# Constants on TensorE ahead of the first products, the early totals in another bank, and a new order of loads and work

**Profiler page.** The page is one execution under the profiler, slowest core; times in us unless marked ns, Lnnn a source line. Parts: engine busy times, 40 slices in busy tenths (PEclk is TensorE's granted clock), DMA queues, the critical chain, the costliest instruction groups (busy, mean ns, idle before and its releaser), DMA issues.

```text
span 257.9 us, 4692 instructions; the slowest of 8 cores (249.8 to 257.9 us)
## 1 busy us (share of the span) xinstructions
PE 237.7 (92%) x1618; PEld 143.7 (56%) x1618; DVE 210.8 (82%) x382; ACT 169.4 (66%) x291; POOL 130.6 (51%) x227
## 2 busy tenths in 40 slices
PE   0473899999999999999999999999999999999994
PEld 0353789999798765444343444444444444444594
DVE  0598479999989998799699996777994488999984
ACT  1026147958796999968797799944955563966341
POOL 2330022445803228429396429654169899649940
PEclk9999579999999999999999999999999999999999
DMA  5999979991048529996889997899885000017955
GB/s 132 250 236 325 257 226 262 319 324 53 27 138 253 239 51 222 360 345 170 265 304 213 186 290 288 152 234 273 281 223 224 0 3 0 1 42 211 310 213 206
DMA packets 17447, 52.28 MB, mean 203 GB/s; under 512 B 2192, under 2 KB 2832, under 8 KB 17424
## 3 DMA queue, kind: packets, MB, share of 16 engines
q1 hardware_dynamic: 17424, 51.99, 67.8%
HBM read 47.78 MB, written 4.19 MB: 202 GB/s over the span
## 4 chain that ended last, share of the span: by engine, by line
PE 88%; DMA 7%; SPq 3%; DVE 0%; issue 0%; ACT 0%; DVEq 0%
PE z L1445 21%; PE z L1447 21%; PE z L1448 21%; DMA w_raw<-w_t 7%; PE hb L1333 6%; PE tp L1313 5%; PE hb L1335 3%; PE red L1404 3%; PE z L1456 1%; PE z L1458 1%; PE z L1457 1%; SPq L312 1%; PE hb L1381 1%; PE red L1345 1%; SPq L331 1%; PE z L1345 0%
## 5 line engine op out<-in xcount | busy, mean ns | idle before, releaser
L1448 PE MATMUL z<-yt_hi,w_lo 128*128 128x512 f16 (+2 forms) x320 | 103.8, 334 | 0.0
L1447 PE MATMUL z<-yt_lo,w_hi 128*128 128x512 f16 (+2 forms) x320 | 103.8, 334 | 0.0
L1445 PE MATMUL z<-yt_hi,w_hi 128*128 128x512 f16 (+2 forms) x320 | 102.9, 334 | 0.0
L549 POOL TENSOR_TENSOR xo<-xo 128x1024 f32<-128x1024 f32 x16 | 38.4, 2422 | 25.2 <-DVE xo L1085 12.6
L516 POOL TENSOR_SCALAR ve<-mv 128x2 f32<-128x2 f32 (+1 forms) x20 | 9.0, 448 | 74.9 <-DVE mv L924 58.9
L1445 PEld LDWEIGHTS z<-yt_hi,w_hi 128*128 128x128 f16 x320 | 31.0, 99 | 26.7 <-issue 2.5
L1448 PEld LDWEIGHTS z<-yt_hi,w_lo 128*128 128x128 f16 x320 | 31.3, 98 | 25.3
L1447 PEld LDWEIGHTS z<-yt_lo,w_hi 128*128 128x128 f16 x320 | 31.3, 98 | 24.1
L921 DVE BATCH_NORM_STATS2 bn<-xo 128x6 f32<-128x512 f32 x50 | 31.7, 677 | 13.8 <-DMA xo<-x_nat 13.6
L688 ACT ACTIVATE yt_hi<-tp 128x512 f16<-128x512 f32 x32 | 18.1, 595 | 23.6 <-PE tp L1313 23.4
L921 DVE BATCH_NORM_STATS2 bn<-xr 128x6 f32<-128x512 f32 x50 | 31.6, 674 | 0.0
(11 more groups left out here) (148 smaller groups left out, 382.3 us busy)
## 6 DMA issues: line engine op xcount, KB each, us to landing
xo<-x_nat SPq DMA_DIRECT2D x32, 512.0 KB, 8.4
xr<-x_nat SPq DMA_DIRECT2D x32, 512.0 KB, 9.5
w_raw<-w_t SPq DMA_DIRECT2D x16, 512.0 KB, 9.6
xr<-x_t SPq DMA_DIRECT2D x16, 256.0 KB, 4.9
out_t<-xo SPq DMA_DIRECT2D x15, 256.0 KB, 2.8
g<-a_t SPq DMA_DIRECT2D x2, 512.0 KB, 11.5
b_pre<-lora_b SPq DMA_DIRECT2D x1, 320.0 KB, 7.8
b_pre<-lora_b SPq DMA_DIRECT2D x1, 192.0 KB, 15.1
```

The source lines that it names most:

```text
L549: q.tensor_tensor(second, second, first, ALU.add).then_inc(s_fold, 1)
L1445: mm(out, w_hi[:, w, ks], yt_hi[:, k, cols], start=(k == 0 and (start == 0 or f == GROUPS - 1)), stop=False)
L1447: mm(out, w_hi[:, w, ks], yt_lo[:, k, cols], start=False, stop=False)
L1448: mm(out, w_lo[:, w, ks], yt_hi[:, k, cols], start=False, stop=False)
```

**Starting point.**

- time before, median of 3: 260.34 us (259.61 to 262.22)
- the profiled execution's own time: 259.72 us
- span of its slowest core (core 4): 257.9 us
- spans of the eight cores: 249.8 to 257.9 us
- TensorE busy on core 4: 237.7 us, 92%
- VectorE busy: 210.8 us, 82%
- ScalarE busy: 169.4 us, 66%
- GpSimd busy: 130.6 us, 51%
- chain that ended last: TensorE 88%, DMA 7%, the DMA queue's engine 3%

**Task.**

```python
def reference(x, W_base, b_base, W_router, b_router, lora_A, lora_B):   # x (2, 2048, 2048)
    xn = _layernorm(x, axis=-1)
    s = attention(xn)      # scores over the batch of two: softmax(q q^T / sqrt(c)) q, added to xn
    g = _silu(ffn(xn))
    return x + s * g

def attention(x):
    q = jnp.transpose(x, (2, 0, 1))
    scores = jnp.einsum('lnc,lmc->lnm', q, q) / c ** 0.5
    return x + jnp.transpose(jnp.einsum('lnm,lmc->lnc', softmax(scores), q), (1, 2, 0))

def ffn(x):                # 8 experts of rank 16
    base_out = jnp.einsum('bsd,od->bso', x, W_base) + b_base
    weights = sparsemax(jnp.einsum('bsd,ed->bse', x, W_router) + b_router)
    h = jnp.einsum('bsd,edr->bser', x, lora_A)
    return base_out + jnp.einsum('bser,bse,ero->bso', h, weights, lora_B)
```

**Patch.**

- Constants on TensorE: before, 16 when the first tile's statistics are there, then 6 and 3 between transposes. After, 10 when the first half of the first tile has landed, 12 when its second half has, 10 and 8 when its statistics are there, 21 in short runs once the identity is there, and then 3 ahead of `gram(0, 0)`, four runs of 3 about `total(0)`, and 3 after `gram(1, 0)`. They write bank z0.
- The totals of A, the router and the first two blocks are written into the bank `red` instead of `hb`, the bank of `hidden`; so `hidden(0)` no longer waits for the first block's scale. `gram` of block 1 moves to a part of z1.
- `total(0)` stands right after `gram(0, 1)`, ahead of two transposes; `hidden(0)` stands ahead of `gram(1, 0)`.
- Loads: both halves of the first block of weights ahead of `load_own(2)`, and `load_vectors` late; the remaining loads, stores and the orders of all engines are permuted in many places.

```diff
-        sums = hb[:, 2 * AUG:CH]
 ...
-            return z[1] if b is None else (z[2], red)[b]
+            return z[1][:, 0:2 * P] if b is None else (z[2][:, 0:P], z[1][:, 2 * P:3 * P])[b]
+        def sums(first, last):
+            return (red if first < 2 + 3 * GRAMS else hb[:, 2 * AUG:CH])[:, first:last]
 ...
             load_own(0)
             load_rest(0)
-            load_vectors()
             load_own(1)
             load_rest(1)
+            load_a(0)
             load_a(1)
-            load_a(0)
+            load_b(0)
+            load_w(0, 1)
             load_w(0, 0)
             load_own(2)
-            load_b(0)
-            load_w(0, 1)
 ...
             def bank_read():
                 if hiddens:
                     pe.wait_ge(s_hraw, hiddens)
-                if totals:
-                    pe.wait_ge(s_scale, totals)
+                if late_totals:
+                    pe.wait_ge(s_scale, 1 + GRAMS + late_totals)
 ...
-            def warm(n):
+            def warm(n, *ready):
+                if ready:
+                    pe.wait_ge(*ready)
                 for _ in range(n):
-                    mm(red[:, 0:2 * P], warm_f16[:, 0:P], warm_f16[:, :], start=True, stop=True)
+                    mm(z[0][:, 0:2 * P], warm_f16[:, 0:P], warm_f16[:, :], start=True, stop=True)
 ...
-            pe.wait_ge(s_const, CONST)
+            pe.wait_ge(s_const, 2)
+            warm(10, s_xo[0], 16)
+            warm(12, s_xr[0], 16)
+            warm(10, s_mv, 1)
+            warm(8)
             pe.wait_ge(s_ident, 1)
-            pe.wait_ge(s_mv, 1)
-            warm(16)
+            warm(4)
+            warm(4)
+            warm(4)
+            warm(3)
+            warm(3)
+            warm(3)
             transposes(0, 0)
-            warm(6)
             transposes(0, 1)
             transposes(0, 2)
-            warm(3)
             gram_aug(0)
             gram_aug(1)
             total_aug()
             transposes(0, 3)
             transposes(1, 0)
             transposes(1, 1)
+            warm(3)
             gram(0, 0)
             gram(0, 1)
+            warm(3)
+            warm(3)
+            total(0)
+            warm(3)
+            warm(3)
             transposes(1, 2)
             transposes(1, 3)
+            hidden(0)
             gram(1, 0)
-            total(0)
-            hidden(0)
+            warm(3)
             base(0, 0, 4, tile=0, part="high")
 ...
```

On VectorE the first block's norm and scale also move ahead, before the last parts of A:

```diff
             tile_lo(1, 0)
             aug_lo(0)
+            gram_sum(0)
             aug_lo(1)
+            block_scale(0)
             aug_lo(2)
-            gram_sum(0)
             aug_lo(3)
-            block_scale(0)
```

More of the change, by code:

```diff
@@ L379, in _ @@
+            load_own(4)
+            load_w(2, 0)
+            load_w(2, 1)
             load_rest(4)
[L380 to L383, removed]
+            load_rest(5)
+            load_own(8)
             load_own(5)
             load_own(9)
+            load_w(3, 0)
+            load_own(6)
             load_rest(6)
-            load_rest(5)
             load_own(7)
-            load_w(3, 0)
+            load_rest(7)
+            load_rest(9)
@@ L390, in _ @@
+            load_own(10)
+            load_b(1)
             load_w(3, 1)
[L391 to L395, removed]
             load_rest(8)
             load_rest(10)
-            load_rest(9)
+            load_w(4, 0)
+            load_own(13)
+            load_rest(11)
+            load_own(12)
             load_own(11)
-            load_own(10)
-            load_own(12)
-            load_rest(11)
             load_rest(12)
+            load_w(4, 1)
@@ L404, in _ @@
             load_own(14)
+            load_own(15)
             load_rest(13)
-            load_w(4, 0)
-            load_w(4, 1)
             load_rest(14)
-            load_own(15)
             load_rest(15)
-            load_own(17)
-            load_rest(17)
             load_own(16)
             load_rest(16)
+            load_rest(17)
+            load_own(17)
+            load_rest(19)
             load_rest(18)
+            load_rest(20)
             load_own(18)
-            load_rest(20)
+            load_rest(21)
@@ L418, in _ @@
             load_own(19)
-            load_rest(19)
+            load_own(20)
             load_own(21)
-            load_own(20)
-            load_rest(21)
+            load_rest(22)
             load_own(22)
-            load_own(23)
-            load_rest(22)
             load_w(5, 0)
             load_rest(23)
-            load_own(24)
             load_rest(24)
+            load_rest(25)
+            load_own(23)
             load_own(25)
@@ L432, in _ @@
             load_w(5, 1)
-            load_rest(25)
+            load_own(24)
+            load_own(26)
             load_rest(27)
-            load_w(6, 1)
-            load_own(26)
             load_own(27)
             load_own(29)
+            load_w(6, 1)
+            load_own(28)
+            load_rest(28)
+            load_rest(31)
+            load_xt(0)
+            load_w(6, 0)
             load_rest(29)
-            load_rest(28)
             load_own(30)
-            load_own(28)
             load_rest(30)
             load_own(31)
-            load_rest(31)
-            load_w(6, 0)
+            load_w(7, 1)
             load_xt(1)
-            load_xt(2)
-            load_w(7, 0)
-            load_xt(7)
-            load_xt(6)
[L452 to L463, removed]
+            load_xt(8)
+            load_w(7, 0)
+            load_xt(3)
+            load_xt(5)
+            load_xt(7)
+            load_xt(9)
+            load_xt(2)
+            load_xt(4)
+            load_xt(10)
+            load_xt(11)
+            store(2)
+            store(1)
+            load_xt(6)
             load_xt(12)
             load_xt(14)
-            store(2)
+            store(4)
+            load_xt(13)
+            load_xt(15)
             store(0)
+            store(9)
             store(8)
-            load_xt(15)
-            load_xt(13)
+            store(5)
+            store(7)
+            store(12)
+            store(3)
+            store(11)
+            store(13)
             store(10)
             store(6)
-            store(9)
-            store(7)
-            store(12)
             store(14)
-            store(5)
-            store(13)
-            store(11)
             store(15, 0)
@@ L598, in _ @@
             put_together(5)
+            add_x(0)
             put_together(6)
             put_together(7)
+            add_x(1)
             put_together(8)
             put_together(9)
-            add_x(0)
-            add_x(1)
+            put_together(10)
             add_x(2)
@@ L769, in _ @@
             tile_hi(2, 2)
+            tile_hi(2, 3)
+            hidden_out(1)
             squares(2, 1)
-            tile_hi(2, 3)
             normalise(3)
@@ L776, in _ @@
             normalise(4)
+            weights_hi(2, 0)
+            tile_hi(3, 3)
+            tile_hi(4, 0)
+            diff_squared(0)
+            weights_hi(2, 1)
+            diff_squared(1)
             hidden_out(2)
-            tile_hi(3, 3)
-            squares(3, 0)
-            tile_hi(4, 0)
             tile_hi(4, 1)
-            diff_squared(0)
-            diff_squared(1)
             tile_hi(4, 2)
@@ L800, in _ @@
             tile_hi(6, 3)
+            squares(3, 0)
+            hidden_out(5)
             squares(3, 1)
-            normalise(7)
-            hidden_out(5)
             tile_hi(7, 0)
             tile_hi(7, 1)
+            tile_hi(7, 2)
             gate(0)
@@ L843, in _ @@
             entry0(10)
+            squares(5, 0)
             row_sums(23)
-            row_squares(23)
             diff_squared(8)
             diff_squared(9)
+            row_squares(23)
+            squares(5, 1)
             diff_squared(10)
-            squares(5, 0)
-            squares(5, 1)
             entry0(11)
+            gate(6)
             row_sums(25)
+            diff_squared(11)
             row_squares(25)
-            diff_squared(11)
-            gate(6)
             weights_hi(5, 0)
@@ L859, in _ @@
             entry0(13)
+            row_sums(28)
             gate(7)
+            diff_squared(12)
+            diff_squared(13)
+            row_squares(28)
             gate(8)
-            row_sums(28)
-            row_squares(28)
-            diff_squared(12)
             squares(6, 0)
-            diff_squared(13)
             entry0(14)
             entry0(15)
+            diff_squared(14)
+            gate(9)
             squares(6, 1)
-            diff_squared(14)
             diff_squared(15)
@@ L883, in _ @@
             other_parts(3)
+            weights_hi(7, 0)
+            weights_hi(7, 1)
+            other_parts(4)
+            other_parts(5)
             gate(11)
[L885 to L888, removed]
+            gate(12)
             other_parts(6)
@@ L897, in _ @@
             other_parts(12)
+            gate(13)
             other_parts(13)
@@ L1134, in _ @@
```

(148 more changed lines are left out.)

88 lines of the change are left out of this document (39 added, 49 removed).

**Estimate beforehand.** The prediction took the slowest core's TensorE to bound the kernel: start of real work plus fixed work. Start 5.3 us earlier, less 1 us returned: 260.3 less about 4.3 gives 256.0 us, range 253.2 to 259.3.

**After the run.** New time over old: 0.9938, so faster.

The changed kernel takes 258.29 us (median of 15 runs, 257.11 at best) against 260.41 us for the kernel before (15 runs): ratio 0.9938, 95% interval 0.9914 to 0.9962. By the ratio that is 0.6% faster, where 1.7% had been forecast. Five of the 15 executions of the changed kernel ran with a lower clock on some cores (284 to 302 us; the median without them is 257.7 us), and such executions, which every kernel has, are in the two medians above but not in the ratios and times that follow, and two such cores of one profiled execution are not read either. The profiled execution of the changed kernel took 258.29 us with a span of 256.5 us on its slowest core, now core 1.

What follows compares the result with a forecast made beforehand.

Steps and rivals of the forecast that it cites:

- The earlier start: Slowest core's start: weights near 24.3 us, hidden product at 27 to 30, first base products about 30.5 instead of 35.8.
- The clock: TensorE before the first hidden product: idle 3 us instead of 4.7 should leave the clock up, 2.0 us of the gain.
- The early constants in the shadow of the loads: TensorE's constants at the start: they end near 15 us, while the loads are still under way.
- The end as the start plus a fixed amount of work, less 1 us: Slowest core's TensorE, gapless from 31 us: start 5.3 us earlier, less 1 us, ends about 4.3 us earlier.
- The term that was put at 1 us: Taken off the gain for constants on the path (some 0.3 us) and VectorE, 18.98 of 20 us busy from 40 to 60.
- The rival in the prediction: TensorE, ahead, meets late tiles, splits and weights; the clock falls in new gaps: 263 us; slower by over 1% 0.07.
- The quick core as evidence: Core 3, at full clock, ends at 250.3 us: taken to bear out that the slow start sets the slowest core apart.

**Why the prediction was wrong: the start came as forecast, but what stands behind it was not a fixed amount of work.**

**What caused the outcome.** On the slowest core the first base product comes at 30.6 us instead of 35.8, and from there to the end it takes 3.8 us longer than before (225.9 instead of 222.1); the rest, 1.4 us, is the gain. About 1 us of the 3.8 is a stand of TensorE on every core at the fourth total (the sum of squares of the block of weights number 3, from which its scale is made). The rest comes from loads of x that land too late for a TensorE that is 5 us ahead and for the new orders of work: against the quickest core of the same execution about 2.2 us are lost at the third reduction (the third group of sums over pairs of x tiles) and 0.6 us ahead of it and behind it. With 6.8 of the 52 MB that the DMA queue moves left out and every instruction kept, seven of eight cores needed 190.6 to 190.8 us from the first reduction to the end, instead of 190.7 to 193.6, and the time was 256.1 to 257.5 us.

**The earlier start: right in size, in part by luck.** 30.5 us had been forecast for the first base product, 29.5 to 31.2 us came on the eight cores. The first block of weights had been put at 24.3 us and had landed by 21.3 us, 4.9 us earlier than before where 2 had been forecast. The wait for it, put at 3 us, was none. What the weights gave beyond the forecast went on the way: the 61 constants end at 16.3 us, the transposes and A's products follow them, and TensorE stands 1.3 and 1.2 us for VectorE's sums of the diagonals. The first hidden product, freed from the scale, began at 27.0 us, the early end of what had been forecast, and lasted 2.8 us instead of 4.8, the 2.0 us that had been laid to the clock; the gram of block 1 and three constants follow it to 30.6 us.

**The clock: right.** Before, TensorE stood 4.66 us until 26.18 us and its granted clock from 26 to 30 us was 0.50, the 1.2 GHz level; after, it is 1.00 there and 0.999 or more as a mean on every core. The Trainium skill ("TensorE: Matmul & The Clock Gate", Part 1) says that a gate halves the array's clock after TensorE has stood idle; the trace of the kernel before agrees, with 0.50 behind the 4.66 us. With the constants of before the clock fell on two of the six cores read, so the new ones do hold it up. But they are not what made the slow cores quicker: with the constants of before, two slow cores whose clock fell to 0.69 and 0.64 on average from 24 to 28 us still had their first base products at 30.0 and 30.7 us, and the weights had landed by 21.4 us on all eight cores, against up to 26.1 us before. The new order of the loads, the bank and the orders around the first total are what is left to give the gain; they were not tried one by one.

**The early constants in the shadow of the loads: wrong, and it cost the quick cores.** Their end had been put at 15 us. The 61 constants end at 16.3 us on the slowest core, the transposes follow without a gap, and the chain of waits runs through them. With the constants of before, the first transposes came at 12.7 to 14.4 us instead of 15.2 to 16.9, and the cores that kept the clock had their first base products at 27.5 to 28.4 us. Over the change the quickest core went from 249.8 to 252.6 us.

**The end as the start plus a fixed amount of work, less 1 us: this is the step that failed.** The prediction took it that what stands behind the first base products would take as long as before, and took off 1 us for a busy VectorE. It held in the kernel before, where the time from the first reduction to the end is 189.7 to 190.3 us on every core, early or late. It did not hold once the late cores started early. The term that was put at 1 us measured 3.8 us, in two parts:

- The stand at the fourth total, 0.8 us of idle time in the waits and 1.0 us more between two starts than usual. The page names no engine for it ("issue"). The total waits until ScalarE has copied the seventh hidden product out of the bank; the new order of TensorE puts the products that the first two gates need behind that hidden product, and ScalarE has the gates ahead of the copy: 1.28 us of table load and 1.45 us of gates. With the copy ahead of the gates the stand was gone on all eight cores. The Trainium skill ("ScalarE: Activation LUTs", What ACT_TABLE_LOAD costs) gives 1283 ns for the load of a table, 1.28 us in the trace, and about 1380 ns more for a drain at every switch; none shows here, as the gate begins 1.29 us after the load's start. With the total moved behind six more blocks of base products instead, a stand of the same size came at the next hidden product and 0.8 us more at the mixed transposes.
- The landing of x. The changed kernel's chain on its slowest core, in order (start, us, what):

```profile
88.77 2.37 POOL xo L552
91.14 0.02 issue
91.16 14.95 DMA xo<-x_nat
...
118.27 5.62 POOL xo L552 x2
123.89 0.04 issue
123.93 1.05 PE red L1408 x4
```

GpSimd's fold of a pair (its adding up) frees a place at 91.1 us, the load into it lands 15 us later, VectorE makes the statistics, GpSimd the factors and the fold, and the third reduction, which TensorE reaches at 121.3 us, gets its second half at 123.9, 2.2 us later than where nothing holds it. On this core VectorE stands for these loads:

```profile
102.28 1.29 DVE L924 BATCH_NORM_STATS2 bn<-xo 128x6 f32<-128x512 f32 x2 [1.06 <-DMA xo<-x_nat]
106.20 1.28 DVE L924 BATCH_NORM_STATS2 bn<-xo 128x6 f32<-128x512 f32 x2 [2.63 <-DMA xo<-x_nat]
```

On core 2 of the same execution it does not, and that core needs 190.7 us from the first reduction on instead of 193.6. The wait has to be read at its place: over the whole kernel VectorE waits 14.7 us for halves of x on core 1 and 9.9 us on core 2, but also 14.5 us on core 1 with less of x loaded, which needs 190.7 us.

The load on this chain is a half of tile 15, and the third reduction is over tiles 8 to 11. It waits all the same, as each engine takes its work in order: VectorE now has the statistics of tile 15 ahead of the products of tiles 8 to 11 (before, between them), and GpSimd now has the factors of tiles 14 and 15 ahead of their fold. In the kernel before the fold stood ahead of those factors. On its slowest core the half of tile 15 landed at 111.1 us, 5.0 us later than here, and the fold was done at 120.7 us, 4.4 us before TensorE came for it:

```profile
116.03 4.68 POOL L549 TENSOR_TENSOR xo<-xo 128x1024 f32<-128x1024 f32 x2 [4.89 <-DVE xo L1085]
120.79 0.21 POOL L516 TENSOR_SCALAR ve<-mv 128x2 f32<-128x2 f32 x1
```

So this load is late for the new orders of VectorE and GpSimd, not later than it was. Putting the fold back ahead of the factors was not tried.

**The rival in the prediction** (loads and splits come too late for a TensorE that is ahead) was the right mechanism, smaller than feared. It had been read as something that the new order might do; the kernel with the changed beginning and all later orders of before shows that it comes with the early start itself. There the late cores waited up to 2.7 us at a transpose near 67 us, needed 191.9 to 195.0 us from the first reduction on, and the kernel took 259.59 us, 0.9958 of before. The new order takes that wait away and meets the next one at 122 us. Moving the third reduction 5 us later took its wait away and left three cores at 192.4 to 192.9 us.

**The quick core as evidence: read too far.** That a quick core, core 3, ends at 250.3 us had been taken to mean that a slow one with a quick start would end near it. Core 3 had its weights early because its loads landed early (20.9 against 26.1 us on core 4), and its x came early too (the half of tile 15 at 98.4 against 111.1 us). A slow core is slow in both, and only the first half of that was changed.

**Still open.** Why loads of the same kernel land late on some cores and not on others was not tried. The spans show a pattern: in 20 of the 23 executions of the kernel before that were taken beside the experiments, the four quickest cores are one of each pair 0 and 1, 2 and 3, 4 and 5, 6 and 7, and which one of a pair changes (in its profiled execution 1, 3, 5 and 6). That two neighbours compete while they load would fit, and is not shown. The one core that needed 192.3 us with fewer loads was not followed up.

**What to carry to other kernels.**

When the cores of a chip differ, find out first what makes the slow one slow, and whether a quick start also speeds what it eats later: compare how long each core takes from a point behind the start to its end, and look at the waits of the helping engines for DMA, not at TensorE's alone. A gain at the start is kept only as far as the loads that come next are ahead of need. Constants that fill an idle TensorE must end before its first real input is ready; when work is reordered, look for loads that an early result now waits for though it does not use them; and when a product is moved ahead of another, ask what the engine that empties its bank has in its queue ahead of the copy, a table load included.

**What the runs showed of the hardware that was not expected.**

- The loads of 512 KB halves of x into the own columns needed a median of 8.4 us to land before and 10.3 us after, on the slowest core of each, with the same 52.28 MB in nearly the same span. Those on the chains above took 15.0 and 16.6 us.
- A first ScalarE gate cost 1.28 us of table load at a place where TensorE's row names no engine ("issue").
- The same small instruction of GpSimd (line 523, 128x2) took 0.70 us at 109.4 us and 1.79 us at 113.3 us on core 1, the second time while VectorE ran lines 1086 and 1088 on x (111.97 to 117.1 us); core 2 has the same two durations, 4.9 us earlier.
- A stand of 2.70 us of TensorE went with a clock of 0.83 on average from 60 to 70 us on one core; one of 1.8 us, on another core of the same execution, left that core's mean at 1.000.
- With the constants of before, a clock that averaged 0.69 and 0.64 over 4 us left the first base products at 30.0 and 30.7 us, no later than the 29.5 to 31.2 us of the changed kernel with its clock at 1.00.
